# A state-space block and a routed feed-forward block on one core: in the last batch, z tiles moved ahead of the block products, and the selected rows written by one-hot products in place of a scatter

## The chip, the cores and the metric

The kernel runs on one core of a Trainium2 chip. The metric is the device time of one execution in microseconds. The engines are named as in the profile: PE (TensorE), DVE (VectorE), ACT (ScalarE), POOL (GpSimd), and SP (SyncE, which here only issues DMAs).

## What is computed

```
x: (8, 1024, 256)
h = layernorm(x) * (1 + ca) + sa                  # per-batch rows sa..gb from silu(c) @ wmod
x = x + ga * mixer(h)
h = layernorm(x) * (1 + cb) + sb
out = x + gb * ffn(h)

mixer(h): xi = silu(causal_conv(h @ Wx.T)); z = h @ Wz.T
          B, C = xi @ Wb.T, xi @ Wc.T; dt = softplus(xi @ Wdt.T + b_dt)
          y = scan(xi, B, C, dt) + d * xi; y = groupnorm(y over time, per head)
          return (y * silu(z)) @ Wout.T
ffn(h):   w = h @ router_w + b; thr = 128th largest w of a batch
          sel = the 127 rows with the largest w, in order
          hn = rmsnorm(h[sel]); attention and a gelu MLP over those 127 rows -> x2
          out[sel] = x2 * w[sel]; return out + h * (1 - (w > thr))
```

## The kernel before, in words

One program walks over 8 batches (`NB`) of 1024 tokens (`L`), 8 tiles of 128 tokens. The order of the work on each engine is written out by hand, with semaphores between them. PE's `batch(b, f)` (below L2180) holds the mixer of batch b and, woven in, the feed-forward part of batch f = b - 1; the last batch's feed-forward part stands alone behind the loop, and is called the tail here (PE from L2287, DVE from L1750, ACT from L1147, POOL from L828).

Around the change the order is this. In a batch PE does `x_proj`, `out_(f)` (L2021, the output projection of the batch before), `z_proj` (L1816: 8 tiles, m = 0..3 of each half of 512 tokens), `ffn_wrow(f)` (L2033), and then the block products `bc_product` (L1849), which read `xT` after ScalarE's `x_silu` (L907) and the sums that POOL makes of it in `x_half_sums` (L682 to L692). `ffn_rank` (L2044) and `ffn_idx` (L2054) stand among them and wait for DVE's comparisons (`ffn_rank`, L1509 and L1511) and its one-hot tiles `Pm` (L1523). In batch 7 (`b == NB - 1`) the z tiles are left out, and all 8 stand in the tail. There they surround `gn_stats` (L2010), the averaging product of the group norm. ScalarE takes the z tiles out of PSUM with a silu (`z_silu`, L913), applies the group norm (`gn_apply`, L871), and DVE multiplies by z (L1450); then PE runs `out_`.

In the tail `keep_busy(n)` (L1787) issues n bf16 products of 512 columns whose result nobody reads.

Every output row is first written as a base row: `second_norm` (ACT, L880) gives the normalised row, `base` multiplies by a row, adds a row and adds `xr` (three instructions for two tiles; DVE L1548 and L1550), and SP stores two tiles at a time (`base_stores`). For the last batch pairs 2 and 3 are made by POOL (L767, L770), directly before its `gather` of the selected rows. The 127 selected rows are computed in `x1s`: `ffn_x1`, `ffn_rest`, `ffn_proc` (L1671), `ffn_end` (L1676, which signals `so_ready`). POOL then writes them over the base rows with an indirect DMA, `scatter` (L801), and the program ends when that has landed.

## Time and profile before

| | |
|---|---|
| median of 3 runs | 1333.12 us (1331.97 to 1334.31) |
| profiled execution, its own time | 1330.82 us |
| span of that execution | 1329.1 us |
| mean granted TensorE clock | 0.993 |
| busy: PE, DVE, ACT, POOL | 95%, 75%, 51%, 34% of the span |

A trace gives a start and a duration for each instruction. A timeline merges neighbours of one kind into a row; the bracket at its end is the time the engine stood idle before it and what ended that. An fp32 product counts as two instructions on PE, a transposition or a bf16 product as one.

### The profile page before, as it was taken

Reading aid. Unit: us, or ns where it says so; the run is one execution under the profiler, and the core shown is the slowest. Engines: PE = TensorE matmul, PEld = TensorE weight load, DVE = VectorE, ACT = ScalarE, POOL = GpSimd, SP = SyncE. Lnnn points to the kernel's source line nnn. Section 1 sums busy time; section 2 is a strip of 40 time slices with the busy share of each in tenths; the row PEclk is TensorE's granted clock in tenths of the full one; section 3 lists DMA queues with packets and bytes.
Section 4 is the critical chain, followed back from the end, with each engine's and each line's share of the span. In section 5 each row is a group of like instructions: output and inputs, shape, how many; then the busy total and the mean of one; then the engine's idle time right before and its main releaser. Section 6 shows DMA issues by size and latency. Waiting matters only on the chain.

```text
span 1329.1 us, 28855 instructions
## 1 busy us (share of the span) xinstructions
PE 1268.6 (95%) x11293; PEld 965.1 (73%) x11293; DVE 990.4 (75%) x2627; ACT 681.8 (51%) x1343; POOL 452.4 (34%) x523
## 2 busy tenths in 40 slices
PE   8999999999999999999999999999999997999985
PEld 3687668776778678886687768786788866877643
DVE  3627788787886788867887878867878779877772
ACT  4634644745465553746446554655537454563322
POOL 6216223261316323072233613163230622335131
PEclk9999999999999999999999999999999998999998
DMA  8005001330004200240013300041002400132010
GB/s 276 2 7 155 17 17 44 73 102 32 20 25 101 74 33 21 65 134 17 17 45 73 101 33 20 25 114 61 33 21 77 121 17 16 45 74 69 32 53 4
DMA packets 61783, 75.31 MB, mean 57 GB/s; under 512 B 8520, under 2 KB 48328, under 8 KB 61648
## 3 DMA queue, kind: packets, MB, share of 16 engines
q1 hardware_dynamic: 55632, 67.12, 17.3%
q0 software_dynamic: 6016, 6.35, 1.8%
q8 instruction: 90, 1.47, 0.5%
q14 instruction: 45, 0.37, 0.1%
HBM read 55.28 MB, written 18.11 MB: 55 GB/s over the span
## 4 chain that ended last, share of the span: by engine, by line
PE 76%; DVE 12%; ACT 5%; DMA 3%; issue 2%; POOL 1%; POOLq 0%; SPq 0%; DVEq 0%; ACTq 0%
PE ps L1849 21%; PE ps L1816 16%; PE ps L2021 8%; PE ps L1909 4%; PE ps L1957 3%; PE ps L2165 2%; PE ps L2175 2%; PE ps L1920 2%; PE ps L1899 2%; DVE EC L1643 2%; ACT xc L954 2%; DMA BT<-x 2%; PE ps L2096 2%; PE ps L1972 2%; PE ps L1929 1%
## 5 line engine op out<-in xcount | busy, mean ns | idle before, releaser
L1849 PE MATMUL ps<-hT,ws_s 128*128 128x256 f32 x896 | 204.7, 381 | 0.0
L1849 PEld LDWEIGHTS ps<-hT,ws_s 128*128 128x128 f32 x896 | 167.2, 190 | 21.9
L1250 DVE SCALAR_TENSOR_TENSOR xT<-xc,cols_s,xT 128x512 f32<-128x512 f32 x192 | 140.1, 776 | 2.4
L1359 DVE TENSOR_TENSOR Mt<-ps,Eg 128x512 f32<-128x512 f32 x128 | 82.4, 686 | 57.6 <-ACT Eg L964 34.9
L1849 PE MATMUL ps<-xT,wb_s 128*128 128x256 f32 x512 | 118.6, 386 | 3.4 <-ACT xT L907 3.4
L1816 PE MATMUL ps<-hT,wx_s 128*128 128x512 f32 x256 | 117.6, 603 | 2.0 <-ACT hT L863 2.0
L1849 PEld LDWEIGHTS ps<-xT,wb_s 128*128 128x128 f32 x512 | 98.4, 194 | 20.8 <-issue 7.6
L1816 PE MATMUL ps<-hT,wz_s 128*128 128x512 f32 x256 | 112.8, 593 | 0.1
L2021 PE MATMUL ps<-CT,xT 128*128 128x256 f32 x512 | 111.9, 379 | 0.9 <-DVE xT L1450 0.9
L2021 PEld LDWEIGHTS ps<-CT,xT 128*128 128x128 f32 x512 | 97.2, 190 | 17.8 <-issue 5.0
L793 POOL TENSOR_TENSOR sm<-sm,mhalf 128x1 f32<-128x1 f32 x24 | 14.2, 594 | 245.8 <-DVE sm L1656 221.8
L975 ACT ACTIVATE XB<-ps 128x512 f32<-128x512 f32 x64 | 38.3, 598 | 112.4 <-PE ps L1920 112.4
L1816 PEld LDWEIGHTS ps<-hT,wz_s 128*128 128x128 f32 x256 | 47.9, 190 | 55.4 <-issue 54.2
L1816 PEld LDWEIGHTS ps<-hT,wx_s 128*128 128x128 f32 x256 | 46.1, 190 | 52.3 <-issue 50.6
L757 POOL TENSOR_TENSOR rstdb<-rstdb,mhalf 128x2 f32<-128x2 f32 x32 | 25.6, 801 | 163.8 <-DVE rstdb L1486 163.8
L708 POOL TENSOR_TENSOR EC<-EC,CT 128x512 f32<-128x512 f32 x64 | 79.8, 1273 | 0.6
L964 ACT ACTIVATE Eg<-ps 128x512 f32<-128x512 f32 x128 | 69.4, 595 | 19.2 <-PE ps L1945 19.1
L937 ACT ACTIVATE CT<-ps 128x512 f32<-128x512 f32 x64 | 37.9, 592 | 66.8 <-PE ps L1849 66.8
L937 ACT ACTIVATE BT<-ps 128x512 f32<-128x512 f32 x64 | 37.9, 592 | 64.3 <-PE ps L1849 64.3
L1909 PE MATMUL ps<-Mt,XB 128*64 128x128 f32 x1024 | 70.4, 279 | 0.1
L714 POOL TENSOR_TENSOR xT<-xT,cols_s 128x512 f32<-128x512 f32 x64 | 67.4, 1055 | 7.4 <-PE ps L1920 6.8
L913 ACT ACTIVATE zs<-ps 128x512 f32<-128x512 f32 x64 | 36.9, 595 | 63.1 <-PE ps L1816 63.1
(322 smaller groups left out, 2799.4 us busy)
## 6 DMA issues: line engine op xcount, KB each, us to landing
EC<-carry_scratch SPq DMA_DIRECT2D x32, 512.0 KB, 8.6
xr<-x SPq DMA_DIRECT2D x8, 1024.0 KB, 10.2
x_scratch<-xr SPq DMA_DIRECT2D x32, 256.0 KB, 2.1
BT<-x SPq DMA_DIRECT2D x7, 1024.0 KB, 6.1
out<-Mt SPq DMA_DIRECT2D x28, 256.0 KB, 2.2
CT<-woT SPq DMA_DIRECT2D x8, 512.0 KB, 6.5
modrow<-mod_scratch SPq DMA_DIRECT2D x8, 384.0 KB, 7.7
w_s<-w SPq DMA_DIRECT2D x2, 1024.0 KB, 11.8
```

What stands on the lines that cost most here:

```text
L708: g.tensor_tensor(s, s, CT[:, half, k, :], ALU.mult).then_inc(CE_ready, 1)
L714: g.tensor_tensor(s, s, cols_s[:, :, 5:6].broadcast_to([P, KC, P]), ALU.mult).then_inc(scaled_ready, 1)
L937: a.activation((BT if p in (2, 6) else CT)[:, half, 2 * g:2 * g + 2, quarter(0, p in (2, 4))], proj.bank(q)[:, :].rearrange("p (m n) -> p ...
L964: a.activation(Eg[:, s * HALF:(s + 1) * HALF], ps[s][:, :], ACT.Exp).then_inc(Eg_ready, 1)
L975: a.activation(XB[:, c % 2, 0, :], ps[6][:, :], ACT.Copy).then_inc(Xd_ready, 1)
L1250: ins = v.scalar_tensor_tensor(dst, xcv[:, m, half * HALF + tap:half * HALF + tap + HALF], cols_s[:, m, tap:tap + 1], dst, ALU.mult, ALU.add)
L1359: v.tensor_tensor(Mt[:, c % 2, s * HALF:(s + 1) * HALF], ps[2 + s][:, :], Eg[:, s * HALF:(s + 1) * HALF], ALU.mult).then_inc(Mt_ready, 1)
L1816: ins = t_.matmul(bank[:, :], w[:, k, m * P:(m + 1) * P], hT[:, k, half * HALF:(half + 1) * HALF], start=k == 0, stop=k == KD - 1)
L1849: ins = t_.matmul(proj.bank(q)[:, i * HALF // 2:(i + 1) * HALF // 2], w[:, k, m * P:(m + 1) * P], rhs[:, k, :], start=p in (1, 5) and i + ...
L1909: ins = t_.matmul(y_tile(k, slice(64 * hh, 64 * hh + 64)), XB[:, c % 2, 0, h * STATE:(h + 1) * STATE], Mt[:, c % 2, r * HALF + k * P:r * H ...
L1957: ins = t_.matmul(ps[2 + s][d, k * P:(k + 1) * P], BT[r, c // 4, k, o + d.start:o + d.stop], CT[r, c // 4, k, chunk(c)], start=True, stop= ...
L2021: ins = t_.matmul(ps[4 + j][:, i * D:(i + 1) * D], xT[:, k, t * P:(t + 1) * P], wog_s[:, k, :], start=k == 0, stop=k == KC - 1)
```

## The change

In batch 7 PE does z tiles m = 0..3 of the first half right after `out_(6)`, and tile 0 of the second half after `ffn_wrow(6)`; the other three stay in the tail, two ahead of `gn_stats`, one behind it, followed by `keep_busy(16)`. ScalarE's `z_silu` moves with them. The sums of `xT` for that batch go to other memory (`x_sum`), and POOL waits for `J_Z(0, 3)` before it writes them.

In the tail the base rows lie in `BT` and DVE makes all four pairs (pair 2 before `ffn_x1`, pair 3 after `ffn_last_rest`). They aren't stored early. PE turns the eight one-hot tiles `Pm` into `selT` (taken out of PSUM by ScalarE). `ffn_last_rest` computes what has to be added to a selected base row, without `xs` and with the gate less one. When it is complete, eight products `selT` x `x1s` spread the 127 rows over all 1024 rows in four PSUM banks. Pairs 0 and 2 are added to the base rows by DVE; for pairs 1 and 3 PE has put the base rows into the bank with an identity product (between `ffn_w1` and `ffn_w2`), and ScalarE copies the sum out. Four plain stores end the program. POOL's `scatter` of the last batch is gone. `ffn_w2` now waits for the first half of the gelu only, and for the second before its fifth product.

The new semaphores (`sel_turned`, `sel_ready`, `sel_filled`, `rows_dve`, `rows_act`) are left out of the diff:

```diff
--- before
+++ after
@@ -251,9 +251,13 @@
 
-            rows = EC[:, 0:T * D] if b == NB - 1 else Mt[:, :, :].rearrange("p a n -> p (a n)")
-            return rows.rearrange("p (t n) -> p t n", t=T)
-
-        def x_sums(b):
-
-            rows = zs[:, 0:2, :] if b == NB - 1 else hT[:, :, :]
-            return rows.rearrange("p k (i n) -> p (k i) n", i=2).rearrange("p i (k n) -> p i k n", k=KD)
+            if b == NB - 1:
+                return BT[:, 1, :, :].rearrange("p a n -> p (a n)").rearrange("p (t n) -> p t n", t=T)
+            return Mt[:, :, :].rearrange("p a n -> p (a n)").rearrange("p (t n) -> p t n", t=T)
+
+        def x_sum(b, i):
+
+            if b == NB - 1:
+                o = (i % 2) * HALF // 2
+                return (hT[:, :, o:o + HALF // 2] if i < 2
+                        else zs[:, 1:1 + KD, HALF + o:HALF + o + HALF // 2])
+            return hT[:, i // 2, (i % 2) * HALF:(i % 2 + 1) * HALF].rearrange("p (k n) -> p k n", k=KD)
 
@@ -314,2 +318,4 @@
 
+        selT = xc[:, 0:L].rearrange("p (t n) -> p t n", t=T)
+
         junk = oT_
@@ -459,3 +469,4 @@
                      (J_P(1, 3, 1), 2), (J_P(1, 4, 1), 1)]
-        proj = ring("proj", ps[0:4], x_order + z_order + bc_order, x_order + bc_order + z_order)
+        proj = ring("proj", ps[0:4], x_order + z_order + bc_order,
+                    x_order + z_order[0:5] + bc_order + z_order[5:])
         ffn_order = [(q, q % 4) for q in range(26)]
@@ -540,6 +551,3 @@
                     rows = slice(2 * j, 2 * j + 2)
-                    if b == NB - 1 and j >= 2:
-                        sp.wait_ge(base_step, 3 * (j - 1))
-                    else:
-                        sp.wait_ge(base_ready, at(base_ready, b, j + 1 if b == NB - 1 else i + 1))
+                    sp.wait_ge(base_ready, at(base_ready, b, i + 1))
                     sp.dma_start(out[bass.ds(b * L + 2 * j * P, 2 * P), :].rearrange("(t p) n -> p t n", p=P),
@@ -580,3 +588,7 @@
             x1_stores(NB - 1)
-            base_stores(NB - 1, (2, 3, 0, 1))
+            for j in range(4):
+                sp.wait_ge(rows_act if j % 2 else rows_dve, j // 2 + 1)
+                sp.dma_start(out[(NB - 1) * L + 2 * j * P:(NB - 1) * L + 2 * (j + 1) * P, :]
+                             .rearrange("(t p) n -> p t n", p=P), h2_(NB - 1)[:, 2 * j:2 * j + 2, :]
+                             ).then_inc(base_stored[j], 16)
             sp.wait_ge(x1_stored, at(x1_stored, NB - 1, 64))
@@ -584,3 +596,3 @@
                 sp.wait_ge(base_stored[j], at(base_stored[j], NB - 1, 16))
-            sp.wait_ge(scattered, at(scattered, NB - 1, 16))
+            sp.wait_ge(scattered, at(scattered, NB - 2, 16))
 
@@ -671,3 +683,3 @@
 
-                t, n = x_sums(b), 4 * half
+                t, n = [x_sum(b, i) for i in range(4)], 4 * half
                 x11, x12 = (xT[:, 0:KD, quarter(half, first)] for first in (True, False))
@@ -678,9 +690,10 @@
                     pool.wait_ge(*proj.full(b, J_Z(1, 3)))
-                elif later(b):
+                else:
+                    pool.wait_ge(*proj.full(b, J_Z(0, 3)))
                     pool.wait_ge(gd_ready, at(gd_ready, b - 1, 8))
                 if half and f is not None:
...
...
@@ -758,15 +771,2 @@
 
-            def base(b, j):
-
-                q, h2 = slice(2 * j, 2 * j + 2), h2_(b)
-                n = 3 * (j - 2)
-                pool.wait_ge(base_rows_ready, at(base_rows_ready, b, 1))
-                pool.wait_ge(hn2_ready, at(hn2_ready, b, 2 * j + 2))
-                for row, op in ((cg_(b), ALU.mult), (sg_(b), ALU.add)):
-                    n += 1
-                    g.tensor_tensor(h2[:, q, :], h2[:, q, :], row.unsqueeze(1).broadcast_to([P, 2, D]), op
-                                    ).then_inc(base_step, 1)
-                    pool.wait_ge(base_step, n)
-                g.tensor_tensor(h2[:, q, :], h2[:, q, :], xr[:, q, :], ALU.add).then_inc(base_step, 1)
-
             def take_waits():
@@ -828,4 +828,2 @@
             f = NB - 1
-            base(f, 2)
-            base(f, 3)
             gather(f)
@@ -835,3 +833,2 @@
             small_pow(f, fs2_ready, frr2_ready, 4)
-            scatter(f)
 
@@ -909,3 +906,6 @@
             def z_silu(b, half, pair):
-                for m in (2 * pair, 2 * pair + 1):
+                z_silu_tiles(b, half, (2 * pair, 2 * pair + 1))
+
+            def z_silu_tiles(b, half, ms):
+                for m in ms:
                     q = J_Z(half, m)
@@ -1075,9 +1075,6 @@
                 last_tap(b, 0)
-                if not last:
-                    z_silu(b, 0, 0)
-                if not last:
-                    z_silu(b, 0, 1)
+                z_silu(b, 0, 0)
+                z_silu(b, 0, 1)
                 last_tap(b, 1)
-                if not last:
-                    z_silu(b, 1, 0)
+                z_silu_tiles(b, 1, (0,) if last else (0, 1))
                 x_silu(b, 0, 0)
@@ -1147,7 +1144,5 @@
             f = NB - 1
-            z_silu(f, 0, 0)
-            z_silu(f, 0, 1)
-            z_silu(f, 1, 0)
+            z_silu_tiles(f, 1, (1, 2))
             gn_apply(f, (0,))
-            z_silu(f, 1, 1)
+            z_silu_tiles(f, 1, (3,))
             gn_apply(f, (1,))
@@ -1155,2 +1150,6 @@
             second_norm(f, range(4))
+            act.wait_ge(sel_turned, 1)
+            for j in range(2):
+                ins = a.activation(selT[:, 4 * j:4 * j + 4, :].rearrange("p t n -> p (t n)"), ps[1 + j][:, :], ACT.Copy)
+            ins.then_inc(sel_ready, 1)
             ffn_hnT(f)
@@ -1165,2 +1164,6 @@
             ffn_gelu(f)
+            for j in (1, 3):
+                act.wait_ge(sel_filled, j + 1)
+                a.activation(h2_(f)[:, 2 * j:2 * j + 2, :], ps[j][:, :].rearrange("p (t n) -> p t n", t=2), ACT.Copy
+                             ).then_inc(rows_act, 1)
 
@@ -1628,4 +1631,2 @@
                     dve.wait_ge(*ffn.full(b, q))
-                    if b == NB - 1:
-                        dve.wait_ge(base_stored[r], at(base_stored[r], b, 16))
                     v.scalar_tensor_tensor(scr[:, h, :], ffn.bank(q)[:, :].rearrange("p (m n) -> p m n", m=4),
@@ -1666,2 +1667,9 @@
 
+            def ffn_last_rest(b):
+
+                chR(dve, b, v.tensor_scalar(sm[:, 13:14], sm[:, 13:14], -1.0, None, ALU.add))
+                chR(dve, b, v.tensor_scalar(x1s, x1s, sm[:, 11:12], None, ALU.mult))
+                chR(dve, b, v.scalar_tensor_tensor(x1s, hs, sm[:, 13:14], x1s, ALU.mult, ALU.add))
+                chR(dve, b, v.tensor_tensor(x1s, x1s, modrow[:, 2, :], ALU.mult))
+
             def ffn_proc(b):
@@ -1759,6 +1767,12 @@
             ffn_probs(f, range(4))
+            base(f, 2, 2)
             ffn_x1(f)
-            ffn_rest(f)
+            ffn_last_rest(f)
+            base(f, 3, 3)
             ffn_proc(f)
             ffn_end(f)
+            for j in (0, 2):
+                dve.wait_ge(sel_filled, j + 1)
+                v.tensor_tensor(h2_(f)[:, 2 * j:2 * j + 2, :], h2_(f)[:, 2 * j:2 * j + 2, :],
+                                ps[j][:, :].rearrange("p (t n) -> p t n", t=2), ALU.add).then_inc(rows_dve, 1)
 
@@ -1832,3 +1846,2 @@
                 pe.wait_ge(*proj.prev(b, q))
-                t = x_sums(b)
                 if p == 2:
@@ -1843,3 +1856,3 @@
                     pe.wait_ge(x_summed, at(x_summed, b, 4 * half + n))
-                    rhs = t[:, n - 1]
+                    rhs = x_sum(b, n - 1)
                 w = {1: W11, 2: W12, 3: S4, 4: W22, 5: S1, 6: S2, 7: S3}[p]
@@ -2172,4 +2185,6 @@
                 bank = ffn.bank(F_W2)
-                pe.wait_ge(*ffn.read(b, F_W1 + 1))
+                pe.wait_ge(*ffn.read(b, F_W1))
                 for f in range(FT):
+                    if f == FT // 2:
+                        pe.wait_ge(*ffn.read(b, F_W1 + 1))
                     ins = t_.matmul(bank[:, 0:D], gT[:, f, :], w2_s[:, f, :], start=f == 0, stop=f == FT - 1)
@@ -2198,4 +2213,4 @@
                     out_(f)
+                z_proj(b, 0, range(4))
                 if b < NB - 1:
-                    z_proj(b, 0, range(4))
                     z_proj(b, 1, range(2))
@@ -2203,4 +2218,3 @@
                     ffn_wrow(f)
-                if b < NB - 1:
-                    z_proj(b, 1, (2, 3))
+                z_proj(b, 1, (2, 3) if b < NB - 1 else (0,))
                 if f is None:
@@ -2290,6 +2304,6 @@
             pe.wait_ge(Mt_ready, at(Mt_ready, f, 2 * T))
-            z_proj(f, 0, range(3))
+            z_proj(f, 1, (1, 2))
             gn_stats(f)
-            z_proj(f, 0, (3,))
-            z_proj(f, 1, range(4))
+            z_proj(f, 1, (3,))
+            keep_busy(16)
             out_(f)
@@ -2301,3 +2315,6 @@
             ffn_idx(f)
-            keep_busy(40)
+            for t in range(T):
+                ins = t_.transpose(ps[1 + t // 4][:, t % 4 * P:(t % 4 + 1) * P], Pm[:, t, :], ident[:, :])
+            ins.then_inc(sel_turned, 1)
+            keep_busy(36)
             pe.wait_ge(hn_ready, at(hn_ready, f, 1))
@@ -2316,2 +2333,3 @@
             keep_busy(10)
+            pe.wait_ge(sel_ready, 1)
             pe.wait_ge(hnb_ready, at(hnb_ready, f, 1))
@@ -2319,3 +2337,14 @@
             ffn_w1(f)
+            pe.wait_ge(base_ready, at(base_ready, f, 4))
+            for j in (1, 3):
+                for i in range(2):
+                    t_.matmul(ps[j][:, i * D:(i + 1) * D], ident[:, :], h2_(f)[:, 2 * j + i, :],
+                              start=i == 0, stop=True, skip_group_check=i == 1)
             ffn_w2(f)
+            pe.wait_ge(so_ready, at(so_ready, f, 1))
+            for j in range(4):
+                for i in range(2):
+                    ins = t_.matmul(ps[j][:, i * D:(i + 1) * D], selT[0:NSEL, 2 * j + i, :], x1s[0:NSEL, :],
+                                    start=j % 2 == 0, stop=True, skip_group_check=j % 2 == 1)
+                ins.then_inc(sel_filled, 1)
 
```

PE in batch 7, between the output projection of batch 6 and the ranking (`hT,wz_s` are z tiles, `ident,wcol` is `ffn_wrow`, `xT,wb_s` the first block products). Before:

```order
L2021 MATMUL ps<-CT,xT 128x256 x32
L2033 MATMUL ps<-ident,wcol 128x128 x8
L1849 MATMUL ps<-xT,wb_s 128x256 x16
L1849 MATMUL ps<-zs,ws_s 128x256 x4
L2044 MATMUL ps<-ones_b,EC 128x1 x14
```

And changed:

```order
L2034 MATMUL ps<-CT,xT 128x256 x32
L1830 MATMUL ps<-hT,wz_s 128x512 x8
L2046 MATMUL ps<-ident,wcol 128x128 x8
L1830 MATMUL ps<-hT,wz_s 128x512 x2
L1862 MATMUL ps<-xT,wb_s 128x256 x16
L1862 MATMUL ps<-hT,ws_s 128x256 x4
L2057 MATMUL ps<-ones_b,EC 128x1 x14
```

Ten products (five z tiles) now stand between `out_(6)` and the block products.

PE at the head of the tail, from the last product of the scan (`Mt,XB`) to `ffn_wrow`. Before:

```order
L1909 MATMUL ps<-Mt,XB 64x128 x8
L1816 MATMUL ps<-hT,wz_s 128x512 x6
L2010 MATMUL ps<-pk,halfmean 128x8
L1816 MATMUL ps<-hT,wz_s 128x512 x10
L2021 MATMUL ps<-CT,xT 128x256 x32
```

And changed:

```order
L1922 MATMUL ps<-Mt,XB 64x128 x8
L1830 MATMUL ps<-hT,wz_s 128x512 x4
L2023 MATMUL ps<-pk,halfmean 128x8
L1830 MATMUL ps<-hT,wz_s 128x512 x2
L1801 MATMUL ps<-causal,identb 128x512 x16
L2034 MATMUL ps<-CT,xT 128x256 x32
```

`gn_stats` has two z tiles ahead of it, not three, and one behind it, not five.

PE at the end of the tail, from the turning of the normed rows (`ident,ftmp`) on. Changed (before, the last row is the eight products `w_s,XB`):

```order
L2078 MATMUL ps<-ident,ftmp 128x128 x2
L2178 MATMUL ps<-ftmp,w_s 128x128 x16
L2341 MATMUL ps<-BT,ident 128x256 x4
L2190 MATMUL ps<-w_s,XB 128x256 x8
L2347 MATMUL ps<-ftmp,xc 128x256 x8
```

Four identity products stand between `ffn_w1` and `ffn_w2`, and eight selection products behind the last.

## Rows read from the trace of the kernel before

**Rows 1.** The page, chain that ended last: shares of the span by engine.

```profile
PE 76%; DVE 12%; ACT 5%; DMA 3%; issue 2%; POOL 1%; POOLq 0%; SPq 0%; DVEq 0%; ACTq 0%
```

**Rows 2.** Timeline, head of the tail: start, us, engine, line, what [idle before].

```profile
1221.27 5.42 PE L1816 MATMUL ps<-hT,wz_s 128*128 128x512 f32 x12
...
1224.78 0.16 DVE L1434 TENSOR_TENSOR pk<-pk,ymv 128x4 f32<-128x4 f32 x1
...
1229.17 0.16 DVE L1444 TENSOR_TENSOR gab<-cols_s,gab 128x4 f32<-128x4 f32 x1
...
1232.59 2.92 ACT L871 ACTIVATE xT<-xT,gab 128x512 f32<-128x512 f32 x4
...
1236.38 14.05 PE L2021 MATMUL ps<-CT,xT 128*128 128x256 f32 x64 [0.89 <-DVE xT L1450]
```

**Rows 3.** Timeline of PE in batch 7, from `ffn_wrow` to the ranking.

```profile
1102.36 1.70 PE L2033 MATMUL ps<-ident,wcol 128*128 128x128 f32 x8 [4.01 <-DVE wcol L1470]
1107.48 9.82 PE L1849 MATMUL ps<-xT,wb_s 128*128 128x256 f32 x32 [3.43 <-ACT xT L907]
...
1119.80 0.50 PE L2044 MATMUL ps<-ones_b,EC 128*128 128x1 bf16 x14 [0.77 <-DVE Mt L1511]
```

**Rows 4.** Timeline of batch 7: ACT's last taps and first silu, DVE's first comparison.

```profile
1098.38 2.93 ACT L900 ACTIVATE xT<-xc,cols_s 128x512 f32<-128x512 f32 x4 [3.97 <-PE ps L2021]
...
1106.05 1.29 ACT L907 ACTIVATE xT<-xT 128x512 f32<-128x512 f32 x2 [3.43 <-DVE xT L1250]
...
1111.70 1.14 DVE L1509 TENSOR_SCALAR_CACHE_REDUCE EC<-Eg,wcol 128x896 bf16<-128x896 f32 x1
```

**Rows 5.** Timeline of batch 6: PE's z tiles behind `out_`, and ACT's silu.

```profile
943.29 10.46 PE L1816 MATMUL ps<-hT,wz_s 128*128 128x512 f32 x24
...
954.62 1.14 ACT L907 ACTIVATE xT<-xT 128x512 f32<-128x512 f32 x2
```

**Rows 6.** Windows: busy time by engine, then PEclk (granted clock), DMA share, GB/s.

```profile
1110.00:1112.00 2.00, 2.00 (x6) 1.53 (x6) 1.97 (x4) 0.81 (x2) 0.00 (x0) 0.50 0.00 0
1265.00:1267.40 2.40, 0.04 (x1) 0.00 (x0) 2.37 (x3) 0.00 (x0) 2.14 (x2) 1.00 0.00 1
```

**Rows 7.** Groups by line, 1160 to 1330: DVE L1511, busy us, mean ns, idle before.

```profile
L1511 DVE SCALAR_TENSOR_TENSOR Mt<-Eg,wcol,tri 128x128 bf16<-128x128 f32 x4 | 4.3, 1102 | 0.0
...
L1511 DVE SCALAR_TENSOR_TENSOR EC<-Eg,wcol,tri 128x128 bf16<-128x128 f32 x4 | 2.6, 645 | 0.0
```

**Rows 8.** Timeline: one of those on DVE, and POOL's first and last base rows.

```profile
1258.52 0.35 DVE L1511 SCALAR_TENSOR_TENSOR EC<-Eg,wcol,tri 128x128 bf16<-128x128 f32 x1
...
1259.30 2.62 POOL L767 TENSOR_TENSOR EC<-EC,CT 128x512 f32<-128x512 f32 x2 [5.92 <-ACT EC L880]
...
1265.95 1.26 POOL L770 TENSOR_TENSOR EC<-EC,xr 128x512 f32<-128x512 f32 x1
```

**Rows 9.** Timeline of PE in the tail: behind `ffn_wrow`, and the ranking.

```profile
1255.38 9.66 PE L1787 MATMUL ps<-causal,identb 128*128 128x512 bf16 x44
1267.42 0.50 PE L2044 MATMUL ps<-ones_b,EC 128*128 128x1 bf16 x14 [2.39 <-DVE Mt L1511]
```

**Rows 10.** Timeline of the tail's end, and one base-row instruction of DVE.

```profile
1273.35 0.69 DVE L1550 TENSOR_TENSOR EC<-EC,xr 128x512 f32<-128x512 f32 x1
...
1305.83 0.42 DVE L1651 TENSOR_TENSOR ftmp<-ftmp,ps 128x256 f32<-128x256 f32 x1 [4.36 <-PE ps L2153]
...
1312.76 0.60 ACT L1057 ACTIVATE XB<-ps 128x512 f32<-128x512 f32 x1 [1.19 <-PE ps L2165]
1313.50 3.69 PE L2175 MATMUL ps<-w_s,XB 128*128 128x256 f32 x16 [0.78 <-ACT XB L1057]
1317.82 0.43 DVE L1676 TENSOR_TENSOR ftmp<-ftmp 128x256 f32<-128x256 f32 x1
1318.89 2.59 POOL L801 DMA_INDIRECT out<-ftmp,gidx  x1 [0.37 <-issue]
```

**Rows 11.** What writes `out` in the tail (four stores, one scatter): issue to landing.

```profile
DMA to landing us min/median/max: 2.1/2.1/9.7
```

More of the change, by code:

```diff
@@ L400, in adaln_block @@
         base_ready = sig("base_ready", 4)
-        base_step = sig("base_step", 8)
         x1_stored = sig("x1_stored", 64)
@@ L429, in adaln_block @@
         so_ready = sig("proc_ready")
+        sel_turned = ctx.enter_context(nc.semaphore("last_selection_turned"))
+        sel_ready = ctx.enter_context(nc.semaphore("last_selection_ready"))
+        sel_filled = ctx.enter_context(nc.semaphore("last_rows_filled"))
+        rows_dve = ctx.enter_context(nc.semaphore("last_rows_by_dve"))
+        rows_act = ctx.enter_context(nc.semaphore("last_rows_by_act"))
         scattered = sig("scattered", 16)
@@ L689, in x_half_sums @@
                     pool.wait_ge(*proj.full(b, J_P(0, 4, 1)))
-                g.tensor_tensor(t[:, 2], x22, x12, ALU.subtract).then_inc(x_summed, 1)
+                g.tensor_tensor(t[2], x22, x12, ALU.subtract).then_inc(x_summed, 1)
                 pool.wait_ge(x_summed, at(x_summed, b, n + 2))
-                g.tensor_tensor(t[:, 3], x21, t[:, 1], ALU.subtract).then_inc(x_summed, 1)
+                g.tensor_tensor(t[3], x21, t[1], ALU.subtract).then_inc(x_summed, 1)
             def carry(b, half):
```

4 lines of the change are left out of this document (2 added, 2 removed).

## The prediction

> **What bounds the kernel now.** I read the page first, then the chain that ended last, then the timelines at the places the diff touches. The page's chain gives PE 76% and DVE 12% [rows 1]: what is moved counts only where the chain passes through it. The chain runs through the tail end to end, since there no second batch fills the gaps, so a microsecond saved there is a microsecond of the span. In batch 7 it leaves PE: rows 3 show PE idle 4.01 us before `ffn_wrow`, 3.43 us before the first block products and 0.77 us before the ranking, each time for DVE or ACT. The reader should see that these gaps are where moved z tiles can go, and that the chain through `out_`, the convolution, the comparisons and the ranking on DVE sets when batch 7 goes on.
>
> **The unit costs.** A z tile is 2 fp32 products, four instructions: 12 of them took 5.42 us, 24 took 10.46 us [rows 2, 5], so 0.43 us each and 1.73 us a tile. A 256-column fp32 product is two instructions of 0.22 us (64 in 14.05 us [rows 2]). A `keep_busy` product is 0.22 us (44 in 9.66 us [rows 9]).
>
> **Head of the tail (gain).** Before, eight z tiles (13.8 us) start at 1221.3. The group-norm statistics are ready at 1224.94, but `gn_stats` stands behind three tiles, so it starts at 1221.3 + 5.2 = 1226.5; the coefficients follow 2.8 us later, at 1229.33 [rows 2]. ScalarE could start `gn_apply` then, but has six z tiles to take out first, the sixth of which PE finishes near 1232, and starts at 1232.59. `out_` starts at 1236.38, when DVE has gated the fourth column block. Changed: two tiles end at 1224.8, so `gn_stats` runs at 1225.05 and the coefficients are there at 1227.9. ScalarE has long taken out its two tiles and starts `gn_apply` at once, 4.65 us earlier, and `out_` starts at 1231.7. PE until then: one tile (1.7) and 16 `keep_busy` (3.5) end at 1230.3, so nothing is in the way. The second half is ready by 1235.1, and `out_` needs it only 7 us after its start. **-4.65 us.**
>
> **Batch 7 (nothing).** PE takes up five tiles, 8.65 us of work, against 8.2 us of idle time [rows 3]. From the end of `out_(6)` at 1098.35 (4.01 us before 1102.36): four tiles to 1105.3, `ffn_wrow` to 1106.3, one tile to 1108.0. ScalarE now takes four tiles out between its two groups of last taps, so the second group starts near 1105.9 instead of 1098.38 [rows 4], ends at 1108.8, and with one more tile (0.6 us) the two silus are done at 1110.5, where before they were at 1107.34 [rows 4]. Batch 6, with this order, agrees: z tiles start at 943.29, the silus end at 955.76, 12.5 us later [rows 5]; here 12.1 us. So the block products start at 1110.5, after an idle time of 2.5 us. Up to the ranking there are 40 instructions, 8.7 us at full clock: 1119.2. The comparisons are ready at about 1119.75 [rows 3], so PE still waits for DVE, with half a microsecond to spare. DVE gets the router row from ScalarE at 1111.5 (two copies of 0.5 us behind the silus) and is busy with the convolution until 1111.70 [rows 4]. Before, the late start was paid at half clock: 32 products took 9.82 us [rows 3] at a granted clock of 0.50 [rows 6], and it cost nothing either. What hides the five tiles is the DVE chain; with that gone they would cost what they overrun. **0 us**, bounds -0.9 (POOL's first sum now begins 3 us later, past most of the convolution taps it ran beside) to +8.1 (below).
>
> **The comparisons (gain, capped).** L1511 took 0.35 us where POOL was idle [rows 8], but 0.65 and 1.10 us on average over the two groups of four [rows 7]: 6.9 us for what would be 2.8. The long ones stand between 1259.3 and 1267.2, exactly where POOL makes base pairs 2 and 3 [rows 8]. These go to DVE, so DVE would be done about 4.1 us sooner, at 1263.3 in place of 1267.4. But PE's 44 `keep_busy` products stay and end at 1265.04 [rows 9]; the ranking stands behind them. So only the 2.39 us that PE idled there is won. **-2.35 us.**
>
> **The selection tiles (nothing).** Eight transpositions come behind `ffn_idx`, four `keep_busy` go. At half clock eight took 1.70 us [rows 3], so at full clock about 0.9, against 0.9 taken away. ScalarE's two copies fall where it waits.
>
> **Base pairs 2 and 3 on DVE (nothing).** Three instructions of 0.69 us each [rows 10], 2.2 us a pair. Pair 2 stands before `ffn_x1`, where DVE idled 4.36 us [rows 10]. Pair 3 comes behind the rest of the selected rows: they begin some 2 us behind the start of L1651 at 1305.83 [rows 10], and with a small instruction more and an addition less they end near 1309.4, so pair 3 is ready at 1311.6. PE asks for it at 1312.7 and DVE is wanted again at 1317.3. If that cover were gone, each would cost 2.2 us.
>
> **Identity products (cost).** Four, eight instructions, 1.75 us, directly behind `ffn_w1`: from 1312.6 to 1314.35. `ffn_w2` started at 1313.50, on the second gelu half [rows 10]; now that half is there when the identity products end, so splitting the wait gives nothing here. **+0.8 us.**
>
> **The end (gain).** Before, from the end of L1676 at 1318.25: POOL issues at 1318.89, the scatter lands 9.7 us later [rows 11] at 1328.6, and the span ends at 1329.1, 10.85 us behind L1676. Changed: eight products, 16 instructions, 3.5 us; the banks fill 1.1, 2.0, 2.9 and 3.7 us after L1676. The last goes through ScalarE (0.60 us for this shape [rows 10]), 4.4 us; its store of 256 KB. How long four stores take that are issued within 2.5 us the tail does not show; one took 2.1 us, the scatter 9.7 [rows 11]. I take 2.1, the same kind of transfer: landed at 6.5, the span ends at 7.0. **-3.85 us.** The Trainium skill (DMA: Bandwidth & Descriptors, Anatomy of one DMA) puts a DMA at 2.0 us plus its bytes at 436 GB/s. By that an estimate is 2.6 us for the last store, and the sum would be half a microsecond smaller.
>
> **Sum:** -4.65 - 2.35 + 0.8 - 3.85 = -10.05 us. Against the profiled execution, span 1329.1 and own time 1330.82, that is 1319.0 and 1320.8. The median shown stands 2.3 us above that execution; I subtract from the median: **1323.1 us**.
>
> **Rival 1: batch 7 overruns.** The slack before the ranking is 0.5 us, and PE idles 2.5 us before its products. An idle time of 4.01 us was followed by half clock [rows 3, 6]; one of 2.39 us in the tail by 1.00 [rows 6]. If the clock falls for as long as before, the 40 instructions take about 13 us in place of 8.7 and batch 7 is 4 us late: 1327. The Trainium skill (TensorE: Matmul & The Clock Gate, What's actually happening) says that throttled is the default and activity releases it; the trace agrees as far as the half clock behind the idle stretch goes. Against: 2.39 us did no harm. Chance 0.15.
>
> **Rival 2: the stores crowd each other.** Four of them at once, or their issues queue: between 2.1 and 9.7 us, say 3 us more: 1326. Chance 0.1.
>
> **Rival 3: more is won.** The -0.9 of POOL's later sum, and `ffn_w2` less late: 1321. Chance 0.1.
>
> **Rival 4: slower than before.** In batch 7 the products run at half clock throughout: 17.4 us in place of 8.7 from 1110.5 on, so the ranking is 8.1 us late; and PE-bound work behind `ffn_idx` goes on at half clock, a microsecond lost for every two. It decides from 12.7 us lost, which takes half clock until past 1137, about 27 us, where before it was gone within 10 us. At 30 us: 1337. Chance 0.03.
>
> **How the numbers follow.** The forecast has the rest, 0.62; its own range is 1321.5 to 1325. With rivals 1 to 3 the range is 1319.5 to 1328: it leaves out rival 4, a clock loss beyond 5 us and a mishap I haven't seen. A measurement of this kernel can tell 0.2%, 2.7 us. Faster by over that (below 1330.4): 0.93; within: 0.04; slower: 0.03.
>
> **What would show it.** In the changed trace, distances from the last scan product: `gn_stats` at +3.8 us, `out_` at +10.4 (before +15.1). In batch 7, first block products about 12.1 us behind the end of `out_(6)`, clock 1.00, and a wait for DVE before the ranking; the distance from `out_(6)` to the last scan product stays 122.9 us. In the tail L1511 all at 0.35 us, and no idle time of PE before the ranking. `ffn_w2` directly behind the identity products. The span ends 7 us behind `so_ready`. Wrong it would be if batch 7 is longer, or the stores land later than 3 us.

## The result, and the profile after

| | before | changed |
|---|---|---|
| median of 6 runs each | 1333.53 us | 1322.96 us |
| lowest to highest | 1331.97 to 1335.4 | 1321.56 to 1324.03 |
| profiled execution, own time / span | 1330.82 / 1329.1 | 1323.37 / 1321.6 |

The ratio is 0.9919 [0.9907, 0.9932]: the changed kernel is faster by 0.8%, 10.6 us between the medians, where 10.05 us were forecast.

The two profiled spans differ by 7.5 us only. The reason is upstream of the change: `out_` of batch 6, ahead of which nothing was edited, starts at 1084.37 us before and at 1087.13 us after, and over the fourteen traces of this study it lies anywhere between 1082.8 and 1087.1 us; the changed kernel alone has it at 1087.13 in one trace and at 1082.84 in another (after_again). So stages are compared here by distances from that start. To the end of the span they are 244.73 us before and 234.47 us after: **-10.26 us**.

| stage | before | after | difference | forecast |
|---|---|---|---|---|
| `out_` of batch 6 to the tail's first z tile | 136.90 | 136.65 | -0.25 | 0 |
| first z tile to `out_` (head of the tail) | 15.11 | 10.47 | -4.64 | -4.65 |
| `out_` to `ffn_wrow` | 18.07 | 18.06 | 0 | 0 |
| `ffn_wrow` to the ranking | 12.97 | 10.42 | -2.55 | -2.35 |
| ranking to `ffn_w1` | 41.46 | 41.41 | -0.05 | 0 |
| `ffn_w1` to `ffn_w2` | 4.62 | 5.41 | +0.79 | +0.8 |
| `ffn_w2` to the rows ready | 4.75 | 4.60 | -0.15 | 0 |
| rows ready to the end of the span | 10.85 | 7.45 | -3.40 | -3.85 |

The page's chain that ended last, shares of the span by engine, against [rows 1]:

```profile
PE 80%; DVE 10%; ACT 5%; issue 3%; DMA 2%; POOL 1%; SPq 0%; DVEq 0%; POOLq 0%; ACTq 0%
```

DVE has lost two points and DMA one, and PE holds four more: what is left is bounded by PE yet more.

**Head of the tail**, timeline of the changed kernel (start, us, engine, line, what, idle before), against [rows 2]. A row's count can be short of the program's: a record is missing here and there (x15 for 16 `keep_busy`), and a row ends with the window asked for (x27 of `out_`):

```profile
1223.78 3.70 PE L1830 MATMUL ps<-hT,wz_s 128*128 128x512 f32 x8
1227.51 0.39 PE L2023 MATMUL ps<-pk,halfmean 128*128 128x8 f32 x2
...
1229.77 3.40 PE L1801 MATMUL ps<-causal,identb 128*128 128x512 bf16 x15
1234.25 6.07 PE L2034 MATMUL ps<-CT,xT 128*128 128x256 f32 x27 [1.08 <-DVE xT L1453]
...
1230.45 2.93 ACT L868 ACTIVATE xT<-xT,gab 128x512 f32<-128x512 f32 x4 [2.33 <-DVE gab L1447]
...
1227.29 0.16 DVE L1437 TENSOR_TENSOR pk<-pk,ymv 128x4 f32<-128x4 f32 x1
...
1230.25 0.16 DVE L1447 TENSOR_TENSOR gab<-cols_s,gab 128x4 f32<-128x4 f32 x1
```

Where ScalarE once took z tiles out until 1232.59 [rows 2], it now idles 2.33 us and is released by `gab`, 0.04 us after it. The chain statistics, coefficients, `gn_apply`, gating, `out_` runs with no queue ahead of it on either engine. The 1.08 us of PE behind the `keep_busy` are the end of that chain.

**Batch 7**, timelines of PE and DVE, and a window (busy time by engine, then granted clock, DMA share, GB/s), against [rows 3, 4, 6]:

```profile
1100.94 7.03 PE L1830 MATMUL ps<-hT,wz_s 128*128 128x512 f32 x16
1107.81 1.04 PE L2046 MATMUL ps<-ident,wcol 128*128 128x128 f32 x8
1108.68 1.88 PE L1830 MATMUL ps<-hT,wz_s 128*128 128x512 f32 x4
1113.09 7.14 PE L1862 MATMUL ps<-xT,wb_s 128*128 128x256 f32 x32 [2.52 <-ACT xT L904]
1120.07 1.89 PE L1862 MATMUL ps<-hT,ws_s 128*128 128x256 f32 x8
1121.79 0.49 PE L2057 MATMUL ps<-ones_b,EC 128*128 128x1 bf16 x14
...
1121.51 0.17 DVE L1520 TENSOR_TENSOR rank<-later_,above 128x8 f32<-128x8 f32 x1
```

```profile
1112.00:1114.00 2.00, 0.92 (x4) 0.87 (x5) 1.67 (x4) 2.00 (x5) 0.89 (x1) 1.00 0.00 0
```

The block products come 12.0 us behind the end of `out_` of batch 6 (forecast 12.1), after 2.52 us of idle time, at a granted clock of 1.00. But no wait stands before the ranking: DVE turned to L1520 at 1121.51, and PE reached the ranking by itself at 1121.79. PE, not DVE, sets it, 34.66 us behind the start of `out_`, where it was 35.43 before. This matters below. The prediction had PE's side of this meeting nearly right and DVE's late: DVE was through with the comparisons 34.38 us behind `out_`, where before it was 35.41. Its convolution, before and changed:

```profile
1102.36 9.43 DVE L1250 SCALAR_TENSOR_TENSOR xT<-xc,cols_s,xT 128x512 f32<-128x512 f32 x12
```

```profile
1105.12 8.54 DVE L1253 SCALAR_TENSOR_TENSOR xT<-xc,cols_s,xT 128x512 f32<-128x512 f32 x12
```

The twelve instructions take 0.9 us less. POOL's first sum starts 4.3 us before they end in the kernel before, and 0.5 us before it now. The 8.54 us are in all eleven traces with z tiles moved, and 9.43 (9.42 in one) in the three others; no run isolates POOL's part in it.

**Comparisons and ranking in the tail**, timelines, against [rows 7 to 9]:

```profile
1253.23 9.66 PE L1801 MATMUL ps<-causal,identb 128*128 128x512 bf16 x43
1262.73 0.49 PE L2057 MATMUL ps<-ones_b,EC 128*128 128x1 bf16 x14
...
1255.19 0.35 DVE L1514 SCALAR_TENSOR_TENSOR EC<-Eg,wcol,tri 128x128 bf16<-128x128 f32 x1
...
1261.01 0.17 DVE L1520 TENSOR_TENSOR rank<-later_,above 128x8 f32<-128x8 f32 x1
1263.88 0.16 DVE L1522 TENSOR_TENSOR rank<-rank,ps 128x8 f32<-128x8 f32 x1 [2.71 <-PE ps L2057]
```

DVE is through at 1261.0, and then waits 2.71 us for PE, which is still at its 44 `keep_busy` products: the wait has changed sides, as forecast. Every L1514 (L1511 before) takes 0.35 us.

**The end**, timeline, against [rows 10, 11]:

```profile
1306.23 0.60 ACT L1057 ACTIVATE XB<-ps 128x512 f32<-128x512 f32 x1 [0.84 <-PE ps L2178]
1307.82 1.89 PE L2341 MATMUL ps<-BT,ident 128*128 128x256 f32 x8
1308.02 0.60 ACT L1057 ACTIVATE XB<-ps 128x512 f32<-128x512 f32 x1 [1.19 <-PE ps L2178]
1309.55 3.62 PE L2190 MATMUL ps<-w_s,XB 128*128 128x256 f32 x16
...
1313.72 0.43 DVE L1684 TENSOR_TENSOR ftmp<-ftmp 128x256 f32<-128x256 f32 x1
1314.20 3.72 PE L2347 MATMUL ps<-ftmp,xc 127*128 127x256 f32 x16 [1.04 <-DVE ftmp L1684]
...
1317.10 0.69 DVE L1776 TENSOR_TENSOR BT<-BT,ps 128x512 f32<-128x512 f32 x1 [1.04 <-PE ps L2347]
1317.96 0.60 ACT L1167 ACTIVATE BT<-ps 128x512 f32<-128x512 f32 x1 [1.13 <-PE ps L2347]
```

```profile
DMA to landing us min/median/max: 2.2/2.2/2.2
```

The four stores took 2.2 us each from issue to landing. The last copy of ScalarE ends at 1318.56, 4.4 us behind L1684 as forecast; its store is issued there and lands 2.2 us later at 1320.8. The span ends 0.8 us after that, where 0.5 us lay between the scatter's landing and the end before.

### The profile page after: what moved, and what is told of

Its sections match the earlier page's. It is cut to its first block, busy times and chain, and to the rows that moved or that the text cites. A ratio compares the mean times of both kernels' runs of the same rounds, so it can differ in the third digit from the quotient of the medians.

```text
span 1321.6 us, 28933 instructions
## 1 busy us (share of the span) xinstructions
PE 1277.2 (97%) x11329; PEld 972.5 (74%) x11337; DVE 991.6 (75%) x2635; ACT 683.2 (52%) x1347; POOL 442.2 (33%) x515
## 4 chain that ended last, share of the span: by engine, by line
PE 80%; DVE 10%; ACT 5%; issue 3%; DMA 2%; POOL 1%; SPq 0%; DVEq 0%; POOLq 0%; ACTq 0%
PE ps L1862 21%; PE ps L1830 16%; PE ps L2034 8%; PE ps L1922 4%; PE ps L1970 3%; PE ps L2178 2%; PE ps L2190 2%; PE ps L1933 2%; PE ps L1912 2%; PE ps L1985 2%; DVE EC L1644 2%; ACT xc L954 2%; PE ps L2109 2%; PE ps L1942 2%; PE ps L1953 1%
## 5 line engine op out<-in xcount | busy, mean ns | idle before, releaser
L1862 PE MATMUL ps<-hT,ws_s 128*128 128x256 f32 x960 | 219.8, 381 | 0.0
L1862 PEld LDWEIGHTS ps<-hT,ws_s 128*128 128x128 f32 x960 | 179.1, 190 | 23.4
L1862 PE MATMUL ps<-xT,wb_s 128*128 128x256 f32 x512 | 115.9, 379 | 2.5 <-ACT xT L904 2.5
```

What stands on the lines that cost most here:

```text
L1862: ins = t_.matmul(proj.bank(q)[:, i * HALF // 2:(i + 1) * HALF // 2], w[:, k, m * P:(m + 1) * P], rhs[:, k, :], start=p in (1, 5) and i + ...
```

## The experiments

Twelve runs, in three groups. Times are ratios to the kernel before on the same chip, with a 95% interval. Distances are those of the table above, and "+x" is a distance in us from the start of `out_` of batch 6. There is one trace of each run, while a ratio rests on several executions.

### Which part brings what

**z_only**: the changed kernel's order of z tiles; all else as before (base pairs 2 and 3 on POOL, scatter, one wait of `ffn_w2`).

```diff
+            base(f, 2)
+            base(f, 3)
             gather(f)
...
+            scatter(f)
...
-            base(f, 2, 2)
             ffn_x1(f)
-            ffn_last_rest(f)
-            base(f, 3, 3)
+            ffn_rest(f)
```

> The kernel before with the z tiles moved and nothing else: POOL still makes base pairs 2 and 3, the scatter ends the program. My theory: the tail's out_ starts 10.5 us behind its first z tile in place of 15.1, batch 7 keeps its length (136.7 us from out_(6) to the first z tile of the tail), so the time falls by 4.65 us. Rival (the gain comes from batch 7, whose clock is restored): batch 7 gets shorter. Rival (PE pays for five tiles): batch 7 gets longer by 1.7 us a tile, 8.6 us, and the time rises by 4.

The ratio is 0.9966 [0.9952, 0.9979]. The head of the tail takes 10.47 us, as in the changed kernel; `ffn_wrow` to ranking takes 12.98 as before, and rows ready to end 11.06 for 10.85. But the first z tile of the tail comes at +138.89 instead of +136.65: of the 4.64 us won, 2.0 are lost in batch 7 and 0.2 at the end, and 2.48 are left from `out_` of batch 6 on. So the expectation that batch 7 keeps its length failed in this trace, by a stretch of half clock that is taken up under after_again. The medians are 4.7 us apart all the same, as expected; that gap between traced and timed gain stays open (below).

**base_dve**: the change's base pairs on DVE alone, z tiles and scatter as before.

```diff
-            base(f, 2)
-            base(f, 3)
             gather(f)
...
+            base(f, 2, 2)
             ffn_x1(f)
             ffn_rest(f)
+            base(f, 3, 3)
             ffn_proc(f)
```

> The kernel before with all base pairs of the last batch on DVE, in other memory and stored early; scatter and z tiles as before. My theory: DVE's comparisons of the ranking run at 0.35 us each, and the ranking on PE starts 10.4 us behind ffn_wrow in place of 13.0, since PE is held by its 44 keep_busy products from then on: 2.5 us less, the only difference. Rival (the longer comparisons were a matter of ScalarE's or the DMA's traffic, not of POOL): no difference. Rival (pair 2 or 3 on DVE delays the chain at the end): less than 2.5 us gained.

The ratio is 0.9982 [0.9967, 0.9996]. `ffn_wrow` to ranking takes 10.43 us, L1493 (the comparison there) 0.35 us throughout, and the distance to the end is 2.47 us less. As expected.

**pool_back**: the changed kernel, with POOL making base pairs 2 and 3 once more, into `EC`, which nobody reads.

```diff
             f = NB - 1
+            base(f, 2)
+            base(f, 3)
             gather(f)
```

> The changed kernel, where POOL in addition does the six instructions that it did before for base pairs 2 and 3, on memory that nobody reads, at the same place. Nothing waits for them but POOL's gather. If POOL's reading beside DVE is what made the comparisons long, they come back to 0.65 and 1.1 us on average, the ranking starts 13.0 us behind ffn_wrow in place of 10.4, and the time is 2.5 us above the changed kernel. If not, the time is that of the changed kernel.

The ratio is 0.9947 [0.9927, 0.9967]. The ranking is back at 12.98 us behind `ffn_wrow`, and the groups of comparisons are those of [rows 7]:

```profile
L1530 DVE SCALAR_TENSOR_TENSOR Mt<-Eg,wcol,tri 128x128 bf16<-128x128 f32 x4 | 4.3, 1104 | 0.0
```

Nothing waits for these POOL instructions, and DVE does the same work as in the changed kernel, so their being there beside it is what costs. With base_dve this settles the step: it is contention, worth 2.5 us. From `out_` of batch 6 to the end it is 3.0 us more than in after_again, the trace of the changed kernel with the same loss in batch 7: 2.56 us are the ranking, and 0.46 a stretch of half clock behind it. The Trainium skill (SBUF — State Buffer, Who interferes with whom) says that a DVE instruction with two SBUF inputs contends with a GpSimd instruction that reads SBUF. The trace agrees: the comparison that reads `Eg` and `tri` goes from 0.35 us to 1.10 on average in this group.

**no_z**: the changed kernel with the z tiles' order of before.

```diff
-                z_proj(b, 0, range(4))
                 if b < NB - 1:
+                    z_proj(b, 0, range(4))
...
-                z_proj(b, 1, (2, 3) if b < NB - 1 else (0,))
+                if b < NB - 1:
+                    z_proj(b, 1, (2, 3))
```

> The changed kernel with its z tiles put back into the tail, all else changed: it should be slower than the changed kernel by 4.6 us, so 5.5 us faster than the kernel before (ratio 0.996): 2.5 from the comparisons, 3.0 from the end. The half clock in batch 7 comes back and costs nothing, since DVE is awaited before the ranking. If the parts weren't additive, the difference to the changed kernel would be another.

The ratio is 0.9973 [0.996, 0.9985], 3.9 us between the medians for the 5.5 expected. The head takes 15.11 us again, `ffn_wrow` to ranking 10.42, the end 7.49. From `out_` of batch 6 it is 4.08 us less than before. The first stretch of half clock in batch 7 cost nothing, as expected (ranking at +35.44), but a second one behind the ranking, which was not expected, cost 1.2 us; without it the parts would add up to 5.3. Against base_dve this kernel has only the new end to itself: `ffn_w1` to `ffn_w2` 5.40 for 4.62, and 7.49 in place of 11.05 from the rows to the end.

### Two limits left in it

**kb36**: 36 `keep_busy` products in place of 44 ahead of the ranking.

```diff
-            keep_busy(44)
+            keep_busy(36)
             ffn_rank(f)
```

> The changed kernel with 36 in place of 44 keep_busy products between ffn_wrow and the ranking. In the changed trace DVE has the comparisons ready 1.7 us before the ranking starts. If the keep_busy products are what caps the gain, the ranking starts 1.7 us sooner and the time falls by 1.7 us. If the cap is elsewhere, nothing changes; if the shorter filling costs the clock, the granted clock falls behind it and the time rises.

The ranking comes 8.72 us behind `ffn_wrow`, 1.70 earlier. This is the cap named in the prediction, and it was worth 1.7 us of the path: to the end it is 1.7 us less than in after_again, whose trace has the same loss in batch 7. The ratio, 0.9927 [0.9907, 0.9947], doesn't show it: 1.7 us is within its interval.

**all_dve**: all four sums by DVE, so that no identity products and no copies of ScalarE are needed.

```diff
-            pe.wait_ge(base_ready, at(base_ready, f, 4))
-            for j in (1, 3):
-                for i in range(2):
-                    t_.matmul(ps[j][:, i * D:(i + 1) * D], ident[:, :], h2_(f)[:, 2 * j + i, :],
-                              start=i == 0, stop=True, skip_group_check=i == 1)
             ffn_w2(f)
...
-            for j in (0, 2):
+            for j in range(4):
```

> The changed kernel without the four identity products; DVE adds all four pairs at the end, ScalarE copies none. The second product of the MLP then starts right behind the first one (its first gelu half is ready), so it starts 1.6 us sooner: 0.8 that the identity products cost and 0.8 that the split wait now gives. At the end DVE needs 0.72 us a pair and a bank fills every 0.87 us, so the last store is issued 0.1 us later. Time: 1.5 us less than the changed kernel. If DVE becomes the bound at the end, less is gained, by up to 1.4 us.

The ratio is 0.9908 [0.9891, 0.9924]. `ffn_w1` to `ffn_w2` takes 3.68 us in place of 5.41, and the end 7.54 in place of 7.45: four sums in a row on DVE cost 0.1 us more than two shared with ScalarE, the identity products 1.73. That is 1.6 us for the 1.5 expected. The half clock in batch 7 hides it in the sum from `out_` (234.50).

**best**: the edits of kb36 and all_dve together, nothing else.

> The 36 keep_busy products and the end without identity products together: 1.7 + 1.5 = 3.2 us less than the changed kernel, about 13.3 us less than the kernel before (ratio 0.990).

The ratio is 0.9902 [0.9885, 0.9918]. Both steps are there: ranking 8.72 us behind `ffn_wrow`, `ffn_w2` 3.68 behind `ffn_w1`. But from `out_` it is 9.7 us less than before and not 13.3: besides the loss in batch 7, 1.7 us are lost between the transposition of the threshold (L2071) and `ffn_w1` (29.77 for 28.07), at half clock behind short idle times. Timeline of PE there, and windows:

```profile
1274.76 0.32 PE L2071 MATMUL ps<-ident,sm 128*128 128x128 f32 x1 [1.26 <-DVE ftmp L1574]
...
1276.01 3.49 PE L2104 MATMUL ps<-wqkv_s,ftmp 128*128 128x512 f32 x4 [0.71 <-DVE sm L1552]
```

```profile
1272.00:1275.00 3.00, 1.69 (x8) 0.73 (x8) 2.64 (x10) 0.00 (x0) 0.67 (x1) 1.00 0.00 0
...
1277.50:1280.00 2.50, 2.50 (x8) 1.27 (x7) 0.81 (x4) 0.21 (x1) 0.00 (x0) 0.56 0.00 0
```

The four products take 3.49 us; in the changed kernel, behind idle times of 1.22 and 0.71 us, they took 1.95. Ten of the twelve traces without extra filling at this place have such idle times (1.2 to 1.3 us and 0.71) and no loss, and six_z has the loss (2.79 us) with exactly 1.22 and 0.71. So the length of these idle times alone doesn't decide it; what does is open.

**six_z**: one more z tile ahead, six in batch 7 and two in the tail.

```diff
-                z_proj(b, 1, (2, 3) if b < NB - 1 else (0,))
+                z_proj(b, 1, (2, 3) if b < NB - 1 else (0, 3))
...
-            z_proj(f, 1, (3,))
             keep_busy(16)
```

> The changed kernel with a sixth z tile (the last of the second half) in batch 7, none behind gn_stats. PE still idles 2.5 us before the block products, but waits for ScalarE there, which has one tile more to take out (0.55 us), and the ranking in the changed kernel starts without waiting for DVE. So batch 7 gets 0.5 us longer and the tail gains nothing: 0.5 us more. Rival (each tile costs PE its time once the idle time is used): 1.7 us more. Rival (still free): no difference.

The ratio is 0.9947 [0.9928, 0.9966], 5.8 us between the medians. The trace is 5.4 us longer from `out_` on than the first one of the changed kernel and 3.4 longer than after_again, for the 0.5 expected. The block products start 1.0 us later in batch 7 (+26.97, twice what I expected), but behind 1.82 us of idle time and at full clock, so this tile cost less there than the half clock costs with five (first z tile at +137.80, in after_again +138.73). The head of the tail gains nothing (10.47), since its end is the gating on DVE. With a tile less PE waits 2.89 us there, and `out_` then runs at half clock, which costs 3.0 us; another stretch of it costs 1.25 us ahead of `ffn_w1`. None of my three expectations had these losses. The sixth tile was useful filling where it stood. Timeline and window:

```profile
1233.93 11.24 PE L2033 MATMUL ps<-CT,xT 128*128 128x256 f32 x37 [2.89 <-DVE xT L1452]
```

```profile
1235.00:1239.00 4.00, 4.00 (x11) 3.19 (x10) 2.47 (x7) 0.89 (x2) 0.00 (x0) 0.50 0.00 0
```

### Batch 7 and the clock

**after_again**: the changed kernel once more, unedited.

> The changed kernel once more, nothing edited: a second sample of batch 7. Theory: the one trace of it with the clock at 1.00 there (first z tile of the tail 136.65 us behind out_ of batch 6) was the rarer case; here the clock is half for 3 to 4 us at the block products and the tile comes at +138.3 to +138.9. Rival (something in the five variants makes the difference): +136.7 again. Ratio 0.991 to 0.993 either way.

The ratio is 0.991 [0.9891, 0.9929]. Timeline and window of batch 7:

```profile
1108.81 8.83 PE L1862 MATMUL ps<-xT,wb_s 128*128 128x256 f32 x32 [2.53 <-ACT xT L904]
```

```profile
1110.00:1112.00 2.00, 2.00 (x6) 1.56 (x5) 2.00 (x6) 0.83 (x3) 1.73 (x2) 0.50 0.00 0
```

The same program, the same idle time to 0.01 us, and this time the clock is 0.50 behind it. The products take 8.83 us for 7.14, the ranking comes at +36.36 for +34.66, and the first z tile at +138.73. Of the seven traces with five z tiles and this gap, six have it (8.59 us in kb36), and the first one of the changed kernel is the exception.

**fill**: ten `keep_busy` products in the gap.

```diff
                 z_proj(b, 1, (2, 3) if b < NB - 1 else (0,))
+                if b == NB - 1:
+                    keep_busy(10, ps[7])
```

> The changed kernel with ten keep-busy products (some 2.2 us) in the 2.5 us that TensorE stands idle ahead of batch 7's block products. Theory (the half clock there follows the idle stretch, and costs what the block products then take longer, since TensorE and not VectorE sets batch 7's ranking in the new order): granted clock 1.00 through the block products, ranking about 34.7 us and the first z tile of the tail 136.6 to 137.1 us behind out_ of batch 6, against 138.3 to 138.9 in five of the six traces of this order so far; ratio 0.0015 under that of the unchanged changed kernel in the same call (2 us), if most of its executions have the half clock. Rival (the half clock comes and goes by itself, whatever TensorE does before it): half clock and +138.5 here too, ratio equal. Rival (the z tile ends later behind the added products, or xT is what is awaited anyway and nothing else changes): +136.6 but ratio equal, which would say that the timed executions mostly have the full clock.

```profile
1108.81 2.32 PE L1801 MATMUL ps<-causal,identb 128*128 128x512 bf16 x10
1111.50 7.14 PE L1862 MATMUL ps<-xT,wb_s 128*128 128x256 f32 x32 [0.37 <-ACT xT L904]
```

The products start at the same distance (25.96 us), at full clock, and the ranking at +34.67. So the half clock goes with the idle time, and the filling keeps it off, here and in the two kernels below: full clock in three of three traces against one of seven. The z tile comes at +137.23, 1.5 us sooner than in after_again. The ratio, 0.9902 [0.9883, 0.9921], lies 0.0008 below that of after_again, half of the 0.0015 expected and well inside both intervals: in the traces the effect is plain, in the times it is not shown.

**best_fill**: best, with this filling and 41 `keep_busy` in place of 36 behind the selection's transpositions.

```diff
-            keep_busy(36)
+            keep_busy(41)
             pe.wait_ge(hn_ready, at(hn_ready, f, 1))
```

> All of these together: five z tiles, all base sums and selected tiles as in the combined variant (ratio 0.9902), ten keep-busy products ahead of batch 7's block products and 41 in place of 36 behind the threshold's turn, where the clock fell behind idle gaps of 1.26 and 0.71 us. Theory: clock 1.00 in both places, first z tile of the tail at +136.7 (2.0 less), ffn_w1 to ffn_w2 back to 28.1 (1.7 less in executions where it fell), end from out_ of batch 6 about 231.3 to 232.5 us against 235.02; ratio 0.987 to 0.989. Rival (the clock is not set by these gaps): 0.990 and the half clock somewhere again. Rival (five more keep-busy products only push the next step back): ffn_w1 0.8 to 1.1 us later and no gain there.

**0.9881 [0.986, 0.9901]**, 1317.78 us, the fastest of the study. Both clock losses are gone (ranking +34.67; transposition of the threshold to `ffn_w1` 28.08, and that transposition itself not later). For the first this repeats fill. For the second it proves little, since ten of twelve traces had no loss there without the filling. From `out_` of batch 6 it is 231.71 us, 13.0 less than before and 2.8 less than the changed kernel's trace. On the same chip the changed kernel (after_again) had 1321.08 us; the two intervals still overlap by 0.001.

**one_wait**: best_fill, with `ffn_w2` waiting for both gelu halves at once.

```diff
-                pe.wait_ge(*ffn.read(b, F_W1))
+                pe.wait_ge(*ffn.read(b, F_W1 + 1))
                 for f in range(FT):
-                    if f == FT // 2:
-                        pe.wait_ge(*ffn.read(b, F_W1 + 1))
```

> The kernel of best_fill with ffn_w2 waiting once for both halves of the gelu rather than for each half at its first use. Theory: the second half comes 0.8 to 0.9 us behind the first, ffn_w1 to ffn_w2 grows by that (3.7 to 4.5 us), and the products run through without the stop in their middle, so the end moves by only what of the second half's wait is not already spent inside: 0 to +0.5 us. Rival (the split wait hides nothing): no change at all, under 0.1 us. Ratio that of best_fill to within 0.0004.

Ratio 0.9897 [0.9872, 0.9922]. Timeline of PE:

```profile
1307.19 3.69 PE L2183 MATMUL ps<-w_s,XB 128*128 128x256 f32 x16 [0.78 <-ACT XB L1056]
```

`ffn_w1` to `ffn_w2` takes 4.62 us for 3.67 in best_fill, and from `out_` of batch 6 to the end it is 232.76 for 231.71: +1.05. I had expected 0 to 0.5 us at the end, and ratios 0.0004 apart at most; they are 0.0016 apart, well inside their intervals, so the times don't decide it. Split, in best_fill, the sixteen products ran through in 3.62 us: the first eight cover the second gelu half completely, so the whole 0.95 us is won. In the changed kernel the second gelu half ends at 1308.62 and the identity products ahead of `ffn_w2` only at 1309.71, so there the split has nothing to win, as the prediction said.

## Why the prediction came out as it did

- **Head of the tail, -4.65:** -4.64. From the tail's first z tile it is 3.7 us to `gn_stats` (forecast 3.8) and 10.47 to `out_` (10.4). The step held, and in all ten other traces with five or six z tiles moved.
- **Batch 7, 0:** -0.25 in the trace of the changed kernel. The number was met and the cover that it rested on was not there. The step that failed is "PE still waits for DVE, with half a microsecond to spare". I left DVE's comparisons at 1119.75, where they were before, 35.4 us behind `out_`. They were through at 34.38, 1.0 us sooner: the 0.9 us that the prediction names for POOL's later sum, and uses as a bound and for rival 3, belong into this meeting point too. PE came at 34.66 (forecast 34.8). So PE is last, by 0.28 us, and half clock costs in full, 1.7 us from the products to the ranking (10.39 against 8.70 us). The mechanism is that of **rival 1**, at under half of its 4 us, since the half clock lasts 3 to 4 us here and about 10 before [rows 3, 6]; and it is the usual case in the traces, where I gave it 0.15. That the profiled execution of the changed kernel met the 0 is luck: it is the one of seven without the half clock. My argument against it, the 2.39 us of idle time without a loss [rows 6, 9], was one sample: the same 2.39 us in pool_back was followed by a mean clock of 0.74 and 0.69 in the next two windows. The Trainium skill (TensorE: Matmul & The Clock Gate, What's actually happening) has the throttled state as the default, which activity releases. The traces agree, with 1.00 in fill where after_again shows 0.50.
- **The comparisons, -2.35:** -2.55. Cause and cap held: base_dve and pool_back for the one, kb36 for the other. The 0.16 us more than the wait of 2.39 us is overlap of adjoining products: the ranking starts at 1262.73, and the `keep_busy` ahead of it end at 1262.89.
- **Selection tiles and base pairs, 0:** ranking to `ffn_w1` 41.41 for 41.46. Pair 2 left 2.30 us of DVE's 4.36 us wait before L1652; pair 3 ended at 1306.77, a microsecond ahead of the identity products at 1307.82.
- **Identity products, +0.8:** +0.79, and without them all_dve is 1.73 us shorter there. The cost that counts for the choice is the second, since the split wait would otherwise have paid.
- **The end, -3.85:** -3.40. The issue 4.4 us behind L1684 held; landing took 2.2 and not 2.1 us, and from there to the span's end it is 0.8 and not 0.5. The term was too large by 0.45 us. The fit in the Trainium skill (DMA: Bandwidth & Descriptors, Anatomy of one DMA) is one for DMAs that GpSimd issues; put on these stores, which SyncE issues, it made the prediction's estimate of 2.6 us. Measured are 2.2, so for these stores the row decides. Rival 2 (stores crowd each other) is out: all four landed in 2.2 us.
- **The sum:** -10.26 from the start of `out_` of batch 6 against -10.05, by small misses that nearly cancel (-0.25, -0.20, -0.15, +0.45). With the half clock in batch 7, as in after_again, it is -8.17 (236.56 us). If the timed executions mostly have that loss, some 2 us of the agreement in time (10.6 for 10.05) are not explained by these steps.

**What stays open.** The medians are apart by 10.6 us and, in the second measurement, by 11.8; with 8.2 us in the trace that has the common clock loss I would have looked for less. Most kernels with z tiles moved show such an excess of timed gain over traced gain, fill too (12.2 against 9.6), so the loss in the profiled execution doesn't explain it. The traced gains are all counted from one trace of the kernel before, whose execution, 1330.82 us, lies 1.3 to 2.7 us below the medians of that kernel (1332.12 to 1333.53); that may be a good part of the excess, but base_dve and no_z, counted from the same trace, show none. How often the clock falls in unprofiled executions can't be read from here.

## What to carry to other kernels

Before calling a moved piece of work free, ask which engine comes last at the next meeting point in the *new* order, and by how much: half a microsecond of computed slack was none here, because the other engine got faster as well, and an idle time of TensorE that was free behind a late DVE costs in full once TensorE is last. Where work is taken out from under a wait, fill what remains of the idle time, and look at more than one trace before trusting that a clock drop does or doesn't happen. And POOL work moved to "an idle engine" is not free beside DVE: here it stretched eight DVE instructions of 0.35 us, on the path, to averages of 0.65 us for the first four and 1.10 for the others, and the same work on DVE fitted into its waits.

## What the runs showed of the hardware

- An idle time of TensorE of 2.5 us was followed by a granted clock of 0.50 for 3 to 4 us in six traces and by 1.00 in one, and one of each is of identical code. Half clock also followed 2.39 us of idle time in pool_back and not in the kernel before, 2.89 us in six_z, and 1.26 and 0.71 us in best. Idle times of 1.22 and 0.71 us at that place came with it in six_z and without it in the changed kernel, and 1.82 us in batch 7 of six_z came without it.
- Twelve convolution instructions of DVE in batch 7 took 9.43 us in the three kernels with the old order, where POOL's first sum runs beside the last 4.3 us of them, and 8.54 in all eleven with z tiles moved, where it is 0.5 us or none.
- In every trace with z tiles moved, PE stands idle ahead of one group of scan products (L1985) of batch 7, for nothing that the profile shows, 0.27 to 0.88 us, and by different amounts in two executions of one kernel:

```profile
1203.94 0.39 PE L1985 MATMUL ps<-XB 128*64 128x64 f32 x6 [0.27 <-issue]
```

```profile
1201.72 0.39 PE L1985 MATMUL ps<-XB 128*64 128x64 f32 x6 [0.64 <-issue]
```

The first is the changed kernel, the second after_again. The three kernels with the old order have no such row. With the clock's 1.70 us this accounts for the difference between these two executions in batch 7: 136.65 + 1.70 + 0.37 = 138.72, measured 138.73. Its cause was not looked for.
